# A two-layer transformer on eight cores: the whole program planned anew, with 48 warming products instead of 41

## The chip, the cores and the metric

The kernel runs on all eight cores of one Trainium2 chip (trn2). The metric is device microseconds of the slowest core, the median of several runs. Cores 0 to 3 lie on one die, cores 4 to 7 on the other. In the text, PE is TensorE's matmul side and PEld its weight load, DVE is VectorE, ACT is ScalarE, POOL is GpSimd and SP is SyncE, which issues the transfers here.

## The reference

The input x is 4 sequences of 512 tokens with 256 channels; there are 16 heads of 16 channels. Two layers follow each other, the first conditioned on a vector by its "ada" product, the second by a time embedding that goes through a small SwiGLU network.

```python
# layer 0
ada = silu(cond) @ ada_w.T + ada_b
g1, g2, s1, s2, sh1, sh2 = split(ada, 6)
h = ln(x) * (1 + s1) + sh1
q, k, v = heads(h @ qkv_w.T + qkv_b)          # rope on q and k
x = x + (softmax(q k / 4) v @ proj_w.T + proj_b) * g1
h2 = ln(x) * (1 + s2) + sh2
x = x + (gelu(h2 @ fc1_w.T + fc1_b) @ fc2_w.T + fc2_b) * g2
# layer 1
shift1, scale1, shift2, scale2 = split(swiglu(time_emb @ w_t1 + b_t1) @ w_t2 + b_t2, 4)
h = rmsnorm(x, g1) * (1 + scale1) + shift1
x = x + mha(h)                                # rope on q and k, 16 heads
h = rmsnorm(x, g2) * (1 + scale2) + shift2
x = x + swiglu(h @ w_fc + b_fc) @ w_fo + b_fo
```

## The kernel before, in words

**Tiling.** Two cores share one sequence. A core owns 256 of its 512 tokens, the "own" half, and calls the other 256 the second half. Layer 1 needs keys and values of all tokens, so layer 0 is computed for both halves on each core, and layer 1's queries and MLP for the own half only (`query_halves`, `range(2 - u)`). An attention step handles 4 heads and one half of the queries: steps 0 to 3 are layer 0's own half, 4 to 7 its second half, 8 to 11 are layer 1.

**Attention.** The norm is `stats` on DVE (L1102), the inverse `root` on POOL (L1696), `rows` (DVE L1126 or ACT L1441), then `turn`, a transposition on PE (L795), and `modulate` (ACT L1461). Products for queries and keys are `qk` (L808), taken out of PSUM by `take`; their rope is `cosine`, `sine`, `rotate`; then `high` and `low` split the result, `scatter` (L838) and `place` spread it over the heads. `peaks` (L856) are matmuls that find each query's largest score; `reduce` (DVE L1171) takes the maximum; SP writes its negative as a row beside the queries. `scores` (L877), `exp` (ACT L1524) and `values` (L935) follow, then lanes, inverse, output and back, and `project` (L947). In layer 1 the keys of the own half are searched first and those of the second half later; `half`, `hold`, `factor`, `rescale` and `merge` join the two.

**MLP.** Weights come in 20 chunks of 512 columns through two stage buffers (`load_w`, SP). Each chunk is split into a rounded part and the rest: `high_w` (ACT or DVE) and `low_w` (POOL L1751 or DVE). The input is split likewise (`high_h`, `low_h`), and so are the activations (`high_a`; `low_a`, POOL L1738 or DVE L1339). `up` (L974) and `down` (L997) use three products for each pair of parts. A half's MLP has four `up` and four `down` pieces. After it comes `residual` (DVE L1272).

**Head.** `silu` and `widen` prepare the conditioning vector; `mod_0` (L741) multiplies it by the ada weights into 32 rows, `lift` (L1195) copies the result out of PSUM and `column` (L760) turns it into columns that modulate needs. `gates` (L770) is the ada product for the two gates. `net_1` and `net_2` (L741) are the two products of the time network. `still` (L1019, the piece `calm`) fills the zero tile calm and three more tiles on DVE; the fourth, in ps_o, also counts on the semaphore filling, and `root` (L1691) waits for it, beside its stats.

**Warming.** `warm` (L732) is a 128x512 product of calm with itself into a free PSUM bank. Nothing reads it; `NWARM` (L116) is their number.

**What sets the order.** Each engine executes its instructions in order. The program is a list of 726 pieces, each of one kind and one engine. `natural_order` (L278) lists them; `ORDER` (L291) gives, for each kind, the positions of its pieces in the whole program; `program` (L386) sorts by these, and `whole_program` (L405) lets each engine issue its own pieces in that order. `USUALLY` (L127) names the engine for a kind that could run on more than one, and `ELSEWHERE` (L132) lists the pieces that run on the other. `LOADS` (L122) is the order of the loads on SP. Waits follow from the pieces that each reads; PSUM's six ring banks are dealt out in program order by `places` (L438).

```python
def warm(i):
    rooms("warm", i)
    pe.wait_ge(*done("dve", "calm"))
    nc.tensor.matmul(place("warm", i), calm[:, 0:P], calm[:, :], start=True, stop=True
                     ).then_inc(signal["pe", "warm"], 1)
```

## Time and profile before

| | us |
|---|---|
| median of 3 runs (lowest, highest) | 206.17 (205.8, 206.3) |
| profiled execution | 206.69 |
| its span on the slowest core, core 2 | 204.8 |
| PE busy on core 2 | 176.6 (86%) |
| PEld busy | 122.9 (60%) |
| DVE busy | 147.8 (72%) |
| ACT busy | 104.4 (51%) |
| POOL busy | 60.6 (30%) |

The profile is one execution, seen on core 2. The profiled execution took 206.69 us, of which 204.8 lie between core 2's first and last instruction and 1.9 around them. PE and its weight loads overlap, so their shares are not added. A busy PE need not be a fast one: the granted clock says how fast it was allowed to be. The chain of waits follows the work that ended last back to its start; "issue" in it is time in which an engine waited for nothing that the profile shows.

### The profile page before, as it was taken

To read this page: it belongs to the slowest core of one execution; us is meant where nothing else is said; L and a number is where in the kernel's file an instruction comes from. 1 tells how busy PE (TensorE), PEld (TensorE's weight loads), DVE (VectorE), ACT (ScalarE), POOL (GpSimd) and SP (SyncE) were. 2 spreads that over 40 slices of the span, in tenths; PEclk is the share of its full clock that TensorE was granted. 3 is DMA by queue.
4 is the path that set the end of the run, shared out by engine and by line. 5 is a ranking of instruction groups with operands and counts; after the bars stand their busy time and mean duration, and the time that the engine had idled before them with its cause. 6 is when DMAs were issued, how large, how long until landed. Compare 5 with 4: busy or idle time off the path is not lost.

```text
span 204.8 us, 4202 instructions; the slowest of 8 cores (199.7 to 204.8 us)
## 1 busy us (share of the span) xinstructions
PE 176.6 (86%) x1547; PEld 122.9 (60%) x1547; DVE 147.8 (72%) x297; ACT 104.4 (51%) x151; POOL 60.6 (30%) x68
## 2 busy tenths in 40 slices
PE   7788889888988999999939998879789889489993
PEld 5466644544434456985728987646545444369993
DVE  3668866898989787927485499894889998641652
ACT  2015840546858757888036486054694496051440
POOL 0410167367525112463152630252240022100500
PEclk9999997999999999999996999996999999957999
DMA  4998053401036100010052000021102303000001
GB/s 87 207 345 275 9 157 88 142 8 48 1 105 210 52 4 0 0 55 2 3 192 115 0 3 0 4 65 40 54 4 53 103 5 102 0 0 3 0 3 51
DMA packets 6628, 13.29 MB, mean 65 GB/s; under 512 B 1488, under 2 KB 2000, under 8 KB 6352
## 3 DMA queue, kind: packets, MB, share of 16 engines
q1 hardware_dynamic: 6608, 13.02, 21.6%
q8 instruction: 13, 0.21, 0.4%
q14 instruction: 7, 0.06, 0.1%
HBM read 12.70 MB, written 0.26 MB: 63 GB/s over the span
## 4 chain that ended last, share of the span: by engine, by line
PE 49%; issue 16%; DVE 15%; ACT 7%; POOL 6%; DMA 4%; SPq 1%; DVEq 0%; ACTq 0%; POOLq 0%
PE ring L974 10%; DVE top L1171 9%; PE ps_o L935 7%; PE ps_b L997 7%; PE ring L856 6%; PE ring L808 4%; PE ring L838 4%; DMA wf<-in_w_f 4%; PE ring L877 4%; ACT pr L1524 3%; DVE half_top L1171 2%; PE ring L820 2%; ACT kt L1502 2%; PE ring L770 2%; POOL wl L1751 1%
## 5 line engine op out<-in xcount | busy, mean ns | idle before, releaser
L1524 ACT ACTIVATE pr<-ring 128x1024 f32<-128x1024 f32 x48 | 47.7, 1024 | 23.6 <-PE ring L877 21.4
L1171 DVE TENSOR_REDUCE top<-ring 128x2 fp32r<-128x1024 f32 (+1 forms) x48 | 48.1, 1041 | 6.8 <-PE ring L856 6.5
L1751 POOL TENSOR_TENSOR wl<-stage,wh 128x512 fp32r<-128x512 f32 x15 | 19.7, 1317 | 51.5 <-DVE wh L1372 42.1
L856 PE MATMUL ring<-kt,qt 64*128 64x512 f32 (+1 forms) x128 | 24.4, 412 | 6.2 <-DVE half_top L1171 2.0
L935 PE MATMUL ps_o<-pr,va 128*17 128x256 f32 x384 | 26.8, 382 | 0.9 <-ACT pr L1524 0.8
L856 PEld LDWEIGHTS ring<-kt,qt 64*128 64x128 f32 x128 | 11.3, 187 | 20.2 <-issue 5.6
L877 PE MATMUL ring<-qt,kt 64*128 64x256 f32 x192 | 21.5, 315 | 1.9 <-ACT pr L1524 0.6
L877 PEld LDWEIGHTS ring<-qt,kt 64*128 64x128 f32 x192 | 14.6, 188 | 11.9 <-issue 4.2
L734 PE MATMUL ring<-calm 128*128 128x512 f32 x41 | 16.7, 512 | 2.0 <-DVE calm L1020 1.5
L808 PE MATMUL ring<-hf,wf 128*128 128x256 f32 x56 | 14.7, 412 | 2.3 <-ACT hf L1461 1.3
L974 PE MATMUL ring<-hh,wh 128*128 128x256 f32 x64 | 14.9, 318 | 1.1 <-DVE hh L1280 1.0
L935 PEld LDWEIGHTS ps_o<-pr,va 128*17 128x17 f32 x384 | 8.4, 96 | 10.2 <-issue 5.1
L1473 ACT ACTIVATE raw<-ring,col 128x256 f32<-128x256 f32 x14 | 5.9, 471 | 16.2 <-PE ring L808 16.2
L974 PE MATMUL ring<-hh,wl 128*128 128x256 f32 x64 | 14.1, 305 | 0.0
L808 PEld LDWEIGHTS ring<-hf,wf 128*128 128x128 f32 x56 | 10.9, 202 | 5.1 <-issue 2.5
L1696 POOL TENSOR_TENSOR rstd<-rstd,minus_half 128x2 f32<-128x2 f32 (+1 forms) x9 | 5.8, 651 | 27.5 <-DVE rstd L1109 17.1
L1171 DVE TENSOR_REDUCE half_top<-ring 128x2 fp32r<-128x512 f32 x16 | 10.5, 686 | 4.0 <-PE ring L856 4.0
L974 PEld LDWEIGHTS ring<-hh,wh 128*128 128x128 f32 x64 | 11.2, 214 | 2.5 <-DVE hh L1280 2.0
L997 PE MATMUL ps_b<-wl,act_h 128*128 128x256 f32 x48 | 12.5, 294 | 0.0
L997 PE MATMUL ps_b<-wh,act_h 128*128 128x256 f32 x48 | 11.9, 281 | 0.0
L734 PEld LDWEIGHTS ring<-calm 128*128 128x128 f32 x41 | 8.9, 229 | 4.8 <-DVE calm L1020 1.5
L974 PEld LDWEIGHTS ring<-hh,wl 128*128 128x128 f32 x64 | 11.2, 215 | 0.0
(141 smaller groups left out, 312.2 us busy)
## 6 DMA issues: line engine op xcount, KB each, us to landing
stage<-in_w_split SPq DMA_DIRECT2D x20, 256.0 KB, 2.8
pr<-in_w_ada SPq DMA_DIRECT2D x3, 512.0 KB, 8.1
wf<-in_w_f SPq DMA_DIRECT2D x4, 256.0 KB, 8.4
wf<-in_w_t SPq DMA_DIRECT2D x1, 1024.0 KB, 6.1
wf<-in_w_f SPq DMA_DIRECT2D x1, 1024.0 KB, 5.4
row<-in_rows SPq DMA_DIRECT2D x1, 640.0 KB, 5.7
qt<-top_t SPq DMA_DIRECT2D x40, 1.0 KB
xs<-in_x SPq DMA_DIRECT2D x2, 256.0 KB, 5.9
```

The source lines that it names most:

```text
L734: nc.tensor.matmul(place("warm", i), calm[:, 0:P], calm[:, :], start=True, stop=True).then_inc(signal["pe", "warm"], 1)
L808: last = nc.tensor.matmul(bank[:, f * TH:(f + 1) * TH], w[:, k, c:c + P], hf[:, k, tokens(h)], start=(k == 0), stop=(k == KC - 1))
L838: last = nc.tensor.matmul(to, sel[rows, part, a, first:first + P], src[rows, slot, f, :], start=(n == 0), stop=(n == 3))
L856: last = nc.tensor.matmul(found[:, e, :], qt[rows, qh, g, a, t * P:(t + 1) * P], kt[rows, g, a, keys_of(u, c)], start=True, stop=True)
L877: last = nc.tensor.matmul(pair[:, e, s * TH:(s + 1) * TH], kt[rows, g, a, t * P:(t + 1) * P], qt[rows, qh, g, a, :], start=True, stop=True)
L935: last = nc.tensor.matmul(ps_o[32 * h:32 * h + HD + 1, n % 2, :], va[:, t, QUAD * g + h, :], pr[:, 2 * pr_pair(n, tp) + h // 2, h % 2, s, ...
L974: last = nc.tensor.matmul(dst, wp[:, k, c:c + P], hp[:, k, tokens(h)], start=(first and k == 0), stop=(hp is hl and k == KC - 1), skip_gro ...
L997: last = nc.tensor.matmul(ps_b[:, t * C:(t + 1) * C], ap[:, slot, s, t * P:(t + 1) * P], wp[:, f, :], start=(f == 0 and t == 0 and wp is w2l),
L1171: nc.vector.tensor_reduce(to.rearrange("p (e c) -> p e c", e=2)[:, :, a * TT + t], found_of(n, m, c), AX_X, ALU.max, negate=True).then_inc ...
L1473: ins = nc.scalar.activation(raw[:, slot, f], place("qk", u, op, h)[:, f * TH:(f + 1) * TH], ACT.Identity, bias=col[:, b:b + 1])
L1524: nc.scalar.activation(pr[:, 2 * pr_pair(n, tp) + a].rearrange("p e s t -> p e (s t)"), pair_of("scores", n, m)[:, :, :], ACT.Exp, scale=SCALE
L1751: nc.gpsimd.tensor_tensor(wl[:, chunk_at(c)], stage[c % NSTAGE][:, :], wh[:, chunk_at(c)].bitcast(F32), ALU.subtract).then_inc(signal["poo ...
```

## The change

No piece with data is added or removed. Seven warming pieces are added, several pieces go to another engine, the loads come in another order, and every piece has a new position. Read by engine:

- In the head, DVE begins with the stats of the first half and runs calm second, and the stats and rows of the second half come ahead of the first lift. x1 is loaded third. mod_0's second product stands before the first place pieces.
- Eighteen warming pieces stand ahead of gates, where there were twenty-three; three of them stand between the third scatter and gates, where there was one. Two stand inside layer 0, eleven between its last projection and layer 1's first products, where there were three, and eight behind the last projection and one ahead of the last MLP's up, where there were five and four.
- net_2 stands before the first MLP instead of behind the last projection of layer 0.
- At the boundary of the layers, cosine and low of layer 1's first keys go from POOL to DVE.
- The residual of layer 0's second half follows its MLP's last product directly; scores of step 8 and two peaks are drawn ahead of the second half's q/k product.
- In the second pass over layer 1's keys, high_w 14 and 15 and low_w 14 come to DVE; low_w 15 goes to POOL, and high_w 13 runs ahead of that pass; low_a of the last MLP's last pair goes from DVE to POOL; the second modulate of the last turns goes from ACT to DVE.

```diff
-NWARM = 41
+NWARM = 48
-LOADS = ("x0", "cond", "ada0", "col", "eye", "k0", "x1", "q0", "trig0", "trig1", "proj0", "ada1", "ada2",
-         "row_v", "v0", "grow", "t1", "row", "t2", "w1")
+LOADS = ("x0", "cond", "x1", "ada0", "eye", "col", "k0", "q0", "trig0", "ada1", "ada2", "trig1", "v0", "grow",
+         "t1", "row_v", "proj0", "row", "t2", "w1")
...
-    **{("cosine", *at): "pool" for at in ((0, 0, 1), (1, 1, 0))},
+    **{("cosine", *at): "pool" for at in ((0, 1, 1), (0, 0, 1))},
...
-    **{("high_w", *at): "dve" for at in ((0,), (1,), (2,), (7,), (8,), (10,), (13,), (17,), (18,))},
+    **{("high_w", *at): "dve" for at in ((1,), (7,), (8,), (11,), (13,), (14,), (15,), (17,), (18,))},
...
-    **{("lift", *at): "dve" for at in ((0,), (1,))},
-    **{("low", *at): "dve" for at in ((0, 1, 0), (0, 0, 0), (0, 1, 1), (1, 0, 0))},
-    **{("low_a", *at): "dve" for at in ((0, 0, 2), (0, 0, 3), (0, 1, 1), (0, 1, 2), (1, 0, 1), (1, 0, 2), (1, 0, 3))},
+    **{("lift", *at): "dve" for at in ((0,),)},
+    **{("low", *at): "dve" for at in ((0, 1, 0), (0, 0, 0), (0, 1, 1), (1, 1, 0), (1, 0, 0))},
+    **{("low_a", *at): "dve" for at in ((0, 0, 1), (0, 1, 0), (1, 0, 1), (1, 0, 2))},
...
-    **{("low_w", *at): "dve" for at in ((10,), (11,), (15,), (16,), (19,))},
-    **{("modulate", *at): "dve" for at in ((0, 0, 0, 2), (0, 1, 0, 2), (0, 1, 1, 2), (1, 0, 1, 0))},
+    **{("low_w", *at): "dve" for at in ((0,), (8,), (9,), (14,), (19,))},
+    **{("modulate", *at): "dve" for at in ((0, 0, 0, 2), (0, 1, 1, 2), (1, 0, 1, 1), (1, 1, 0, 1))},
...
-    ("dve", "calm"): (0,),
-    ("pe", "warm"): (1, 2, 3, 4, 6, 7, 11, 13, 14, 15, 16, 21, 24, 27, 35, 38, 46, 51, 57, 67, 81, 85, 94, 128,
-        399, 400, 402, 475, 504, 508, 601, 667, 674, 678, 680, 681, 682, 685, 687, 690, 696),
+    ("dve", "calm"): (2,),
+    ("pe", "warm"): (3, 4, 7, 9, 11, 13, 16, 17, 20, 29, 36, 39, 57, 77, 78, 91, 92, 98, 126, 179, 292, 301,
+        389, 390, 391, 394, 396, 398, 400, 404, 406, 409, 410, 481, 487, 517, 544, 659, 675, 678, 680, 685,
+        688, 689, 690, 693, 696, 701),
...
-    ("pe", "mod_0"): (29, 92),
-    ("any", "lift"): (30, 99, 126, 386),
-    ("pe", "column"): (31, 104, 136, 387),
+    ("pe", "mod_0"): (24, 51),
+    ("any", "lift"): (26, 52, 113, 328),
+    ("pe", "column"): (32, 61, 137, 397),
...
-    ("pe", "gates"): (107,),
+    ("pe", "gates"): (99,),
...
-    ("pe", "net_2"): (385,),
+    ("pe", "net_2"): (323,),
...
-    ("dve", "stats"): (17, 36, 284, 392, 394, 477, 479, 676, 686),
-    ("pool", "root"): (18, 37, 285, 393, 395, 480, 484, 677, 688),
-    ("any", "rows"): (20, 45, 304, 397, 403, 486, 492, 679, 689),
-    ("pe", "turn"): (33, 48, 305, 398, 406, 491, 494, 683, 691),
+    ("dve", "stats"): (1, 21, 297, 386, 387, 489, 495, 683, 684),
+    ("pool", "root"): (8, 22, 304, 392, 399, 492, 500, 686, 687),
+    ("any", "rows"): (12, 23, 308, 395, 401, 493, 501, 691, 695),
+    ("pe", "turn"): (27, 37, 317, 403, 405, 502, 504, 697, 699),
...
-    ("pe", "qk"): (39, 42, 63, 68, 415, 416, 499),
+    ("pe", "qk"): (40, 41, 62, 72, 413, 420, 511),
...
-    ("pe", "scatter"): (64, 74, 87, 176, 431, 442, 535),
+    ("pe", "scatter"): (68, 74, 86, 163, 427, 442, 541),
...
-    ("pe", "project"): (274, 282, 364, 384, 663, 672),
-    ("dve", "residual"): (283, 390, 391, 473, 478, 673, 675, 722, 724),
+    ("pe", "project"): (281, 291, 379, 384, 667, 677),
+    ("dve", "residual"): (296, 383, 385, 483, 486, 681, 682, 729, 730),
...
-    ("pe", "up"): (318, 320, 333, 335, 409, 417, 419, 429, 697, 699, 705, 708),
+    ("pe", "up"): (327, 330, 334, 335, 416, 425, 429, 437, 704, 707, 712, 716),
...
-    ("any", "low_a"): (340, 345, 366, 367, 414, 445, 448, 462, 704, 707, 715, 719),
-    ("pe", "down"): (346, 351, 378, 379, 435, 447, 457, 463, 711, 716, 718, 720),
+    ("any", "low_a"): (345, 346, 372, 377, 443, 455, 457, 471, 709, 721, 724, 727),
+    ("pe", "down"): (352, 366, 373, 378, 444, 458, 469, 480, 711, 723, 725, 728),
```

## Rows read from the trace of the kernel before

**Rows 1.** Cores: span from first to last instruction, mean granted clock.

```profile
core 1: 199.7 us, clock 0.982
core 2: 204.8 us, clock 0.956
```

**Rows 2.** The page's 40 slices, core 2: TensorE's granted clock in tenths.

```profile
PEclk9999997999999999999996999996999999957999
```

**Rows 3.** Windows, core 2: busy PE, PEld, DVE, ACT, POOL (instructions), PEclk, DMA share, GB/s.

```profile
30.00:33.00 3.00, 3.00 (x6) 0.78 (x4) 2.05 (x6) 0.00 (x0) 0.84 (x1) 0.50 0.48 171
108.50:111.50 3.00, 2.92 (x14) 2.52 (x13) 1.92 (x3) 2.30 (x3) 1.27 (x1) 0.50 0.19 74
139.00:142.00 3.00, 3.00 (x11) 1.99 (x11) 0.32 (x1) 0.32 (x1) 1.12 (x1) 0.50 0.00 1
180.00:186.00 6.00, 5.01 (x22) 4.35 (x21) 1.68 (x3) 2.54 (x5) 0.00 (x0) 0.50 0.01 3
80.00:100.00 20.00, 19.84 (x202) 15.42 (x195) 12.19 (x24) 14.55 (x20) 9.07 (x7) 1.00 0.05 15
```

**Rows 4.** Windows of core 1, same columns, the first and last of those stretches.

```profile
29.00:32.00 3.00, 3.00 (x12) 1.36 (x12) 2.96 (x7) 0.00 (x0) 0.43 (x1) 1.00 0.68 172
177.00:183.00 6.00, 4.82 (x37) 4.36 (x36) 1.99 (x4) 3.47 (x7) 0.00 (x0) 1.00 0.01 3
```

**Rows 5.** Timeline of the head, core 2: start, duration, engine, line, instruction, idle before.

```profile
0.91 0.48 DVE L1020 MEMSET calm<- 128x512 f32 x1 [0.91 <-PEq L1824]
...
1.72 0.48 DVE L1023 MEMSET ps_o<- 128x512 f32 x1
...
4.61 0.75 DVE L1102 BATCH_NORM_STATS2 stats_t<-xs 128x6 f32<-128x256 f32 x2 [2.40 <-DMA xs<-in_x]
...
5.92 0.72 POOL L1696 TENSOR_TENSOR rstd<-rstd,minus_half 128x2 f32<-128x2 f32 x1 [4.95 <-DVE rstd L1109]
...
6.68 0.74 DVE L1126 TENSOR_SCALAR xn<-xs,mv,rstd 128x256 f32<-128x256 f32 x2 [0.55 <-POOL rstd L1696]
...
8.48 0.29 DVE L1195 COPY lifted<-ring 128x128 f32<-128x128 f32 x1 [0.77 <-PE ring L741]
...
10.94 1.99 PE L808 MATMUL ring<-hf,wf 128*128 128x256 f32 x8 [0.76 <-DMA wf<-in_w_f]
```

**Rows 6.** Chain of waits, boundary of the layers: start, duration, engine, output, line.

```profile
114.65 1.80 POOL turned L1656
...
118.06 1.61 POOL low L1724
...
122.11 0.70 DVE low L1325
```

**Rows 7.** Chain of waits from the second half's MLP to the end.

```profile
129.41 1.61 PE ps_b L997 x12
...
131.99 0.41 DVE xs L1272
...
138.40 3.24 PE ring L808 x8
...
182.39 13.55 PE ring L974 x96
```

**Rows 8.** Timeline of PE at net_2, core 2.

```profile
101.98 1.07 PE L741 MATMUL ring<-wf,thin 128*32 128x256 f32 x16
```

**Rows 9.** Timeline of the last turns and the last MLP, core 2.

```profile
180.34 0.63 PE L795 MATMUL ring<-eye,xn 128*128 128x128 f32 x2
...
187.14 0.30 PEld L974 LDWEIGHTS ring<-hh,wh 128*128 128x128 f32 x2
...
189.98 0.30 PEld L974 LDWEIGHTS ring<-hh,wh 128*128 128x128 f32 x2
```

**Rows 10.** Lines, shapes apart: the low_a pieces that POOL ran, last-MLP form.

```profile
L1738 POOL TENSOR_TENSOR act_l<-sines,act_h 128x512 fp32r<-128x512 f32 x1 | 1.3, 1284 | 12.2 <-ACT act_h L1600 12.2
```

**Rows 11.** Windows of core 6, in the last MLP, columns as in rows 3.

```profile
194.00:198.00 4.00, 4.00 (x32) 4.00 (x32) 1.75 (x4) 1.81 (x4) 0.00 (x0) 0.81 0.00 0
```

More of the change, by code:

```diff
@@ L151 @@
+    **{("sine", *at): "dve" for at in ((0, 1, 0), (0, 1, 1), (1, 1, 0), (1, 0, 0), (1, 1, 1))},
+    **{("take", *at): "dve" for at in ((1, 1, 1),)},
 }
@@ new lines @@
+    ("pe", "mod_0"): (24, 51),
+    ("any", "lift"): (26, 52, 113, 328),
+    ("pe", "column"): (32, 61, 137, 397),
+    ("dve", "mod_0"): (33, 81),
+    ("pe", "gates"): (99,),
+    ("dve", "gates"): (101,),
+    ("pool", "gate_bias"): (211,),
+    ("pool", "gate_proj"): (261,),
+    ("pe", "net_1"): (112,),
+    ("dve", "net_1"): (142,),
+    ("act", "net_gate"): (167,),
+    ("dve", "net_gate"): (318,),
+    ("pe", "net_2"): (323,),
+    ("dve", "net_2"): (402,),
+    ("dve", "stats"): (1, 21, 297, 386, 387, 489, 495, 683, 684),
@@ new lines @@
+    ("pool", "root"): (8, 22, 304, 392, 399, 492, 500, 686, 687),
+    ("any", "rows"): (12, 23, 308, 395, 401, 493, 501, 691, 695),
+    ("pe", "turn"): (27, 37, 317, 403, 405, 502, 504, 697, 699),
+    ("any", "modulate"): (34, 38, 319, 407, 408, 503, 505, 698, 700),
+    ("any", "bias"): (242, 273, 359, 434, 679, 718),
+    ("pe", "qk"): (40, 41, 62, 72, 413, 420, 511),
+    ("any", "take"): (42, 43, 63, 73, 414, 421, 522),
+    ("any", "cosine"): (45, 53, 64, 111, 417, 432, 523),
+    ("any", "sine"): (47, 56, 67, 119, 415, 431, 530),
@@ new lines @@
+    ("any", "low_a"): (345, 346, 372, 377, 443, 455, 457, 471, 709, 721, 724, 727),
+    ("pe", "down"): (352, 366, 373, 378, 444, 458, 469, 480, 711, 723, 725, 728),
+    ("dve", "half"): (475, 497, 507, 543),
+    ("sp", "half_row"): (494, 510, 529, 565),
+    ("any", "hold"): (537, 568, 586, 611),
+    ("pe", "factor"): (616, 617, 633, 657),
+    ("act", "factor"): (623, 637, 638, 662),
+    ("any", "rescale"): (625, 641, 658, 663),
+    ("dve", "merge"): (630, 645, 660, 669),
+    ("dve", "gated"): (706, 714, 715, 722),
@@ L383 @@
+    ("sp", "store"): (731, 732),
 }
```

115 lines of the change are left out of this document (47 added, 68 removed), and 25 rows, old and new, of the table ORDER.

## The prediction

> **What bounds the kernel now.** I read the cores first, then the row of slices, the windows by stage, the chain of waits, and the timeline where the chain turns. The cores [rows 1] are spread: 199.7 us on core 1, 204.8 on core 2, the same program, and the quickest has the higher mean clock. The slices [rows 2] show four dips of TensorE's granted clock on core 2: near slice 6, at 21 and 22, near 27, and at 36 and 37. The windows [rows 3] say what they are: stretches at 0.50, the lower of the two levels (1.2 instead of 2.4 GHz), in each of which PE is busy, so that its work takes twice as long. Core 1 ran the first and the last of these stretches at 1.00 [rows 4]. Each fall came after PE had been short of work: before the gate product, at the boundary of the layers, at the second half of layer 1's norm, and before the last MLP. Between the dips the kernel is bound by full engines (PE is busy 19.84 of 20 us in 80:100 [rows 3]) and, at the turns, by chains that go through DVE, POOL and ACT one piece at a time [rows 5, 6, 7].
>
> **The change, part by part.** Instructions with data stay the same; seven warming products are added, many pieces change engine, and all queues get a new order. I price it where the chain turns.
>
> *Head.* DVE's queue now begins with stats of the first half, and calm comes second. Stats waits for x0, so calm, its three other memsets and every warming piece wait for it too. It began at 4.61 and ran until the root, which took over at 5.92 [rows 5]. Calm's four memsets run from 0.91 to 1.72 + 0.48 = 2.20, 1.29 us; they stood in idle time, and that cover is gone. The root on POOL waits for the last of them (filling), so it starts near 5.92 + 1.29 = 7.2 and ends after its 0.72; rows adds 0.74: 8.7; widen some 0.4 (queued behind rows): 9.1. Then DVE has stats (5.92 - 4.61 = 1.3), the root's wait (0.7) and rows (0.7) of the second half ahead of lift: 2.7, so lift starts at 11.8 where it started at 8.48. What follows (column, mod_0, modulate, first q/k product) kept 10.94 - 8.48 = 2.5 us and keeps it: first product at 14.3, 3.3 us later. Given back: the second half's turn is already done, which I put at 0.5, as mod_0 and column of the second group now stand there. x1 is issued ahead of ada0 and k0, which land later for it, but before 14 us. I take **+2.8**, between +1.3 (calm alone) and +3.3.
>
> *Gate product.* Three warming pieces now stand from the third scatter to the gate product, where there was one, and mod_0's second product left this stretch. The window 30:33 has PE 3.00 us busy at 0.50; at the upper level half comes back, **-1.5**, bounds -1.5 and 0. I take it, as core 1 kept 1.00 there.
>
> *Rest of layer 0.* net_2, 1.07 us on PE [rows 8], moves from behind the last projection to before the first MLP. Its old place lay beside DVE's residual, the new one is in a stretch where PE is full. Cost between 0 (in a gap) and 1.07: **+0.5**.
>
> *Boundary of the layers.* Between the last projection and the first product of the next stage stand eleven warming pieces where there were three; they stand in idle time, and the one row of the fall (PE 2.92 busy in 108.5:111.5) sets the price at 0 to -1.46. Seven of them run off at once and leave PE idle again until the turn, so I take half, -0.7. Then the layer's key rope: cosine and low were POOL's, 1.80 and 1.61 on the chain [rows 6]; on DVE a piece of that size takes 0.70. That is 2.0 less on this chain, but PE had other products meanwhile, and low_w 9 (0.7) now stands ahead of low on DVE. Bounds -2.0 and 0, taken -0.9. Together **-1.6**. The root no longer waits behind POOL's low_w 9, but rows of the other norm comes to DVE in exchange; I count nothing for either, one covering the other.
>
> *Second half of layer 1's norm.* The last product of the MLP ends at 129.41 + 1.61 = 131.02, but the residual starts at 131.99 [rows 7], behind a reduction that waited for that product's successors. The new order lets the residual follow directly: -0.97. The q/k product behind it took 3.24 us in the third fall; with the scores of step 8 and two peaks pulled forward into the thin stretch I expect it at the upper level, half: -1.6. Together **-2.6**, bounds -1.0 (clock falls again) and -2.6.
>
> *Second pass over the keys.* On DVE, high_w 14, high_w 15 and low_w 14 come between the reductions, high_w 13 and low_w 15 leave: one cast more. A subtraction of that size took 0.70 [rows 6], and a cast reads one operand less: **+0.4**, bounds 0 and +0.7, since reductions hold DVE there.
>
> *Tail.* The warming pieces between the two turns move ahead of both: turn two took 0.63 behind them at 0.50 [rows 9], now some 0.4, -0.2; the second modulate goes from ACT to DVE, -0.1. The MLP's four up products took 13.55 us [rows 7]; at the upper level the start-to-start is 189.98 - 187.14 = 2.84 [rows 9], four are 11.4: -2.2 if the clock is kept. Eight pieces after the last projection and one before up stand against five and four, so an idle stretch stays right ahead of up; I take half, -1.1. The last low_a goes from DVE (0.70) to POOL, 1.28 [rows 10], in front of the last product: +0.4, as part is covered by the product's first two thirds. low_w 19 and 18 swap places with the roots and fit in the waits for them. Together **-1.0**, bounds +0.4 and -2.5.
>
> **Sum:** 2.8 - 1.5 + 0.5 - 1.6 - 2.6 + 0.4 - 1.0 = -3.0. The profiled execution took 206.69, so it would take 203.7; the median, 206.17, lies 0.5 below it, so **203.2**.
>
> **Rivals.**
> A, slower: the warming pieces run off in clumps as soon as the queue reaches them, and the clock falls on the slowest core in all four places. Then the clock's terms are gone (1.5 + 0.7 + 1.6 + 1.1 = 4.9) and the head's 2.8 stands: 203.2 + 4.9 = 208.1. It decides from the point where a second fall is not removed. For it: idle stretches do stay at the boundary and before up. Against it: core 1 missed two or three falls with fewer pieces [rows 4].
> B, no change: it falls at the gate product and at the second norm still (1.5 + 1.6): 206.3.
> C, faster: all cores keep the clock everywhere, and DVE and PE absorb half of the head: 203.2 - 0.7 - 1.1 - 1.4 = 200.0. For it: there are more pieces in three of four places.
> D, slower: a lower clock under load. Core 6 was granted 0.81 in 194:198 [rows 11], in the dense last MLP; there 4 us lose 0.8. If all cores stream that MLP at 0.81, some 11.4 + 5.7 (four down products at half an up each) = 17.1 us take 17.1 x 0.235 = 4.0 more: 207.2. Against it: core 2's rows at 187 to 190 are at the full pace. The Trainium skill, "TensorE: Matmul & The Clock Gate", Part 1, says that a peak-current limit takes a whole die to 13/16 of the clock once three of its cores run dense matmuls, and holds it while the load lasts; that speaks against a change that keeps cores dense together. By that rule the MLP would take the 4.0 us; the trace agrees in the level but shows it on that core for a few us only.
> That the change does not do what it says is A.
>
> **How the numbers follow.** Forecast 0.42 (its own range 201.8 to 205.1), C 0.16, B 0.15, A 0.17, D 0.10. Faster is forecast and C, 0.58; within 0.3% (0.6 us, about what a measurement of this kernel can tell from no change) is B, 0.15; slower is A and D, 0.27. The range goes from C's 200.0 up past D to A, 208.1; half of C and half of A lie outside it, 0.17.
>
> **What would show it.** Right: first warming piece after 5 us, first q/k product near 14, first reduction some 3 us late; no 0.50 near the gate product and in the second norm's q/k product; the residual directly behind the MLP's last product; up products at 2.84 from the first or second on. Wrong: 0.50 stretches of 6 us before the last MLP on most cores, a head later than 14.5, PE with new gaps between 45 and 75 us, or 0.81 throughout the last MLP.

## The result, and the profile after

The changed kernel took 209.69 us (median of 4 runs, 209.41 to 211.29), the kernel before 206.13 in runs beside it. The ratio is 1.0191, 95% interval 1.0125 to 1.0257: slower, where 203.2 was forecast, and above the range, which ended at 208.1. The profiled execution took 211.29 us. Lines of the changed kernel stand four below those of the kernel before (L974 is L978).

In the profile after, the cores (span, mean granted clock) and the row of slices of core 0, the slowest, are these. In four of the runs below (e9, e10, e12, e13) whole dies were granted 0.81 for most of the program, in the kernel before too; of those runs I read only stages, where the upper level was granted, and no total.

```profile
core 0: 209.4 us, clock 0.949
...
core 2: 207.0 us, clock 0.967
...
core 4: 205.4 us, clock 0.983
```

```profile
PEclk9999999999799999999999999999559999966999
```

The row has three dips on core 0: slice 11 (in layer 0), 29 and 30 (behind the second norm) and 36 and 37 (before the last MLP). The spread of the cores is as before, but the quickest core is now at 205.4, where it was at 199.7 [rows 1]: the loss is common to all cores, so it is not a matter of the one that fell most often.

To find where it arose, I took for each core the end of the same product in both traces and averaged the difference over the eight cores. "So far" is that sum, "stage" what the stage added.

| up to the end of | forecast, stage | measured, so far | measured, stage |
|---|---|---|---|
| the first q/k product | +2.8 | +3.1 | +3.1 |
| the gate product | -1.5 | +1.7 | -1.5 |
| the last projection of layer 0 | +0.5 | +5.1 | +3.4 |
| the last scatter of layer 1's keys | -4.2 | +3.2 | -1.9 |
| the last projection | +0.4 | +2.8 | -0.4 |
| the program | -1.0 | +4.6 | +1.8 |

The sum, +4.6, is also what the slowest core of the profiled executions shows (204.8 to 209.4). It is more than the 3.6 between the medians, as the profiled execution was the longest of the four. The gate product's -1.5 is not the forecast's: before, only two cores fell there, and on the six others the stage is shorter too, by 0.9 to 1.4 us. Two peaks and their reductions, which stood ahead of that product, stand behind it now and are paid in the next stage.

**The head.** Timeline of core 2, beside [rows 5]:

```profile
4.15 0.75 DVE L1106 BATCH_NORM_STATS2 stats_t<-xs 128x6 f32<-128x256 f32 x2 [4.15 <-DMA xs<-in_x]
5.43 0.48 DVE L1024 MEMSET calm<- 128x512 f32 x1
...
6.24 0.48 DVE L1027 MEMSET ps_o<- 128x512 f32 x1
6.88 0.71 POOL L1700 TENSOR_TENSOR rstd<-rstd,minus_half 128x2 f32<-128x2 f32 x1 [5.90 <-DVE ps_o L1027]
7.62 0.73 DVE L1130 TENSOR_SCALAR xn<-xs,mv,rstd 128x256 f32<-128x256 f32 x2 [0.63 <-POOL rstd L1700]
8.58 0.74 DVE L1106 BATCH_NORM_STATS2 stats_t<-xs 128x6 f32<-128x256 f32 x2
...
11.64 0.28 DVE L1199 COPY lifted<-ring 128x128 f32<-128x128 f32 x1
...
14.08 3.69 PE L812 MATMUL ring<-hf,wf 128*128 128x256 f32 x16 [0.71 <-DVE hf L1392]
```

The fills wait behind stats, the root waits for the fill of ps_o (its releaser says so), and lift starts at 11.64 behind the second half's stats: all as forecast, and the first product starts at 14.08 where 14.3 was forecast.

**The clock and the tail.** Windows of core 2 (columns as in [rows 3]): the boundary, the second norm and the last turns. Then the timeline of the last turns.

```profile
109.50:112.50 3.00, 2.52 (x10) 2.01 (x11) 2.71 (x10) 0.00 (x0) 1.56 (x2) 0.50 0.00 0
141.30:143.30 2.00, 2.00 (x12) 1.51 (x10) 1.62 (x3) 1.64 (x2) 0.79 (x1) 1.00 0.37 89
181.00:187.00 6.00, 4.15 (x17) 3.68 (x18) 2.68 (x5) 1.26 (x1) 0.68 (x1) 0.50 0.01 3
```

```profile
178.53 0.55 POOL L1700 TENSOR_TENSOR rstd<-rstd,minus_half 128x1 f32<-128x1 f32 x1 [4.12 <-DVE rstd L1119]
...
179.36 0.68 DVE L1356 TENSOR_TENSOR wl<-stage,wh 128x512 fp32r<-128x512 f32 x1
179.52 0.93 POOL L1700 TENSOR_TENSOR rstd<-rstd,minus_half 128x1 f32<-128x1 f32 x1 [0.45 <-DVE rstd L1119]
...
180.43 1.26 POOL L1755 TENSOR_TENSOR wl<-stage,wh 128x512 fp32r<-128x512 f32 x1
180.49 1.34 DVE L1133 TENSOR_SCALAR xn<-xs,rstd 128x256 f32<-128x256 f32 x1 [0.44 <-POOL rstd L1700]
...
181.89 0.69 PE L799 MATMUL ring<-eye,xn 128*128 128x128 f32 x2 [1.77 <-DVE xn L1133]
```

The clock fell at the second norm on four cores before and on one after (core 0 fell a little later). At the boundary it fell on all eight before and on seven after, before the last MLP on seven before and on all eight after. In the tail, rows took 1.34 us, from 0.06 after POOL began its weight subtraction to 0.14 after that ended, and the second root took 0.93 where the first took 0.55. The second turn starts 2.2 us after the first (179.67 on that core), where it came 1.2 after it before. There rows stood beside no subtraction of POOL; core 2 of the kernel before:

```profile
179.17 0.44 PE L795 MATMUL ring<-eye,xn 128*128 128x128 f32 x2 [1.86 <-ACT xn L1441]
...
179.60 0.35 DVE L1129 TENSOR_SCALAR xn<-xs,rstd 128x256 f32<-128x256 f32 x1 [0.66 <-PE ring L795]
```

Of the tail's 1.8 us, 1.1 lie ahead of the first up product, which starts 7.2 us after the last projection's end instead of 6.1, nothing in the first two up products, and 0.6 behind them (12.1 us instead of 11.5, in the mean of the cores).

### The profile page after: what moved, and what is told of

It reads as the page before. It is cut to its first block and busy times, and to the rows that moved or that the text cites. A ratio compares the mean times of both kernels' runs of the same rounds, so it can differ in the third digit from the quotient of the medians.

```text
span 209.4 us, 4217 instructions; the slowest of 8 cores (205.4 to 209.4 us)
## 1 busy us (share of the span) xinstructions
PE 179.9 (86%) x1554; PEld 124.3 (59%) x1554; DVE 147.5 (70%) x297; ACT 102.8 (49%) x148; POOL 63.1 (30%) x71
## 5 line engine op out<-in xcount | busy, mean ns | idle before, releaser
L1175 DVE TENSOR_REDUCE top<-ring 128x2 fp32r<-128x1024 f32 (+1 forms) x48 | 48.6, 1042 | 10.5 <-PE ring L860 10.3
L860 PE MATMUL ring<-kt,qt 64*128 64x512 f32 (+1 forms) x128 | 25.0, 424 | 5.4 <-ACT pr L1528 2.0
L939 PE MATMUL ps_o<-pr,va 128*17 128x256 f32 x384 | 29.2, 407 | 0.2
L738 PE MATMUL ring<-calm 128*128 128x512 f32 x48 | 19.6, 497 | 6.5 <-DVE calm L1024 5.8
L881 PE MATMUL ring<-qt,kt 64*128 64x256 f32 x192 | 22.9, 331 | 1.3 <-ACT pr L1528 0.5
L738 PEld LDWEIGHTS ring<-calm 128*128 128x128 f32 x48 | 9.9, 216 | 10.0 <-DVE calm L1024 5.8
L978 PE MATMUL ring<-hh,wh 128*128 128x256 f32 x64 | 14.7, 315 | 1.2 <-DVE hh L1284 1.2
L1465 ACT ACTIVATE hf<-ring,mod 128x256 f32<-128x256 f32 (+1 forms) x10 | 4.7, 517 | 21.3 <-PE ring L799 21.3
L812 PE MATMUL ring<-hf,wf 128*128 128x256 f32 x56 | 13.5, 387 | 1.2 <-DVE hf L1392 0.7
L1700 POOL TENSOR_TENSOR rstd<-rstd,minus_half 128x2 f32<-128x2 f32 (+1 forms) x9 | 6.2, 690 | 26.3 <-DVE rstd L1113 11.9
L978 PE MATMUL ring<-hh,wl 128*128 128x256 f32 x64 | 13.8, 299 | 0.0
L978 PEld LDWEIGHTS ring<-hh,wh 128*128 128x128 f32 x64 | 11.1, 210 | 2.2 <-issue 1.9
L812 PEld LDWEIGHTS ring<-hf,wf 128*128 128x128 f32 x56 | 10.2, 190 | 3.3 <-issue 1.9
L1001 PE MATMUL ps_b<-wh,act_h 128*128 128x256 f32 x48 | 11.9, 280 | 0.0
L1293 DVE SCALAR_TENSOR_TENSOR sines<-ring,col,val 128x256 f32<-128x256 f32 x8 | 3.5, 479 | 11.6 <-ACT val L1576 11.5
```

What stands on the lines that cost most here:

```text
L812: last = nc.tensor.matmul(bank[:, f * TH:(f + 1) * TH], w[:, k, c:c + P], hf[:, k, tokens(h)], start=(k == 0), stop=(k == KC - 1))
L860: last = nc.tensor.matmul(found[:, e, :], qt[rows, qh, g, a, t * P:(t + 1) * P], kt[rows, g, a, keys_of(u, c)], start=True, stop=True)
L881: last = nc.tensor.matmul(pair[:, e, s * TH:(s + 1) * TH], kt[rows, g, a, t * P:(t + 1) * P], qt[rows, qh, g, a, :], start=True, stop=True)
L939: last = nc.tensor.matmul(ps_o[32 * h:32 * h + HD + 1, n % 2, :], va[:, t, QUAD * g + h, :], pr[:, 2 * pr_pair(n, tp) + h // 2, h % 2, s, ...
L978: last = nc.tensor.matmul(dst, wp[:, k, c:c + P], hp[:, k, tokens(h)], start=(first and k == 0), stop=(hp is hl and k == KC - 1), skip_gro ...
L1001: last = nc.tensor.matmul(ps_b[:, t * C:(t + 1) * C], ap[:, slot, s, t * P:(t + 1) * P], wp[:, f, :], start=(f == 0 and t == 0 and wp is w2l),
```

## The experiments

Each run is given by its ratio to the kernel before with its interval, and by what it did to the stages, in the same means over the cores ("so far" as in the table). The diffs are against the changed kernel, in e17 against the kernel before, and are cut to the lines that show the edit; positions that only shift are left out.

### The head

**e1: the fills first.**

```diff
-    ("dve", "calm"): (2,),
+    ("dve", "calm"): (0,),
...
-    ("dve", "stats"): (1, 21, 297, 386, 387, 489, 495, 683, 684),
+    ("dve", "stats"): (2, 21, 297, 386, 387, 489, 495, 683, 684),
```

> The changed kernel with the zero tile's fills first on DVE's queue again, all else as changed. Theory (the head's 3.1 us come from the queue on DVE): the root starts at 5.4 instead of 6.8 us, rows, second stats and lift come 1.4 us earlier, the first q/k product at 12.6 instead of 14.0; the whole program 1.3 us shorter, 208.4. Rival (stats and rows of the second half ahead of lift hold the head by themselves, or PE takes the gain back in layer 0): first product at 13.5 or later, 209.3 or more.

Ratio 1.0167 (1.0084 to 1.0250). DVE did what the theory said: rows started at 5.61 instead of 7.62 on core 2, lift at 10.26 instead of 11.64. But the first product ended as late as in the changed kernel, +3.2 in the mean. Timeline and window of PE, core 2:

```profile
8.62 1.08 PE L745 MATMUL ring<-pr,val 128*32 128x128 f32 x16 [3.15 <-DMA pr<-in_w_ada]
...
10.40 0.78 PE L738 MATMUL ring<-calm 128*128 128x512 f32 x1
```

```profile
9.00:13.00 4.00, 3.73 (x29) 2.75 (x20) 2.67 (x8) 0.47 (x2) 1.89 (x8) 0.63 0.95 239
```

The nine warming products now ran off by 5.5 us, PE waited 3.15 us for the ada weights, and the clock was granted at 0.63 in the mean of 9:13. It fell so on five of the eight cores. The three that kept it (0, 3 and 4) ended the first product only 0.3 us earlier in the mean, so the fall alone does not explain it. The rival's result, for a reason that neither had.

**e13: the fills first, and six more warming products ahead of the ada product.**

```diff
-NWARM = 48
+NWARM = 54
...
-    ("dve", "calm"): (2,),
+    ("dve", "calm"): (0,),
...
-    ("pe", "mod_0"): (24, 51),
+    ("pe", "mod_0"): (30, 57),
```

> The changed kernel with the zero tile's fills first on DVE and six more warming products ahead of the first ada product, loads as changed. Theory (with the fills first the warming ran off at 5.7 us and the clock fell before the first products, which ate the gain): the first q/k product takes 2.0 us again and starts at 12.5 to 13.5, by the landing of the ada weights; it ends 0.5 to 1.2 us earlier than in the changed kernel: 208.5 to 209.2. Rival (only the weights' landing holds the head): it ends as late as in the changed kernel, 15.9.

On the four cores that kept the upper level (0, 1, 4, 5) the first product started at 12.4, 11.9, 12.5 and 11.9 and ended 1.2 to 2.5 us earlier than in the changed kernel, the gate product 1.2 to 2.5 earlier, the last projection of layer 0 1.2 to 2.5. Window of core 1:

```profile
6.00:9.00 3.00, 3.00 (x27) 2.02 (x25) 2.12 (x9) 0.00 (x0) 1.23 (x2) 1.00 0.91 159
```

On these cores the theory holds: the late fills cost about 1.7 us. But e14, whose program is the same up to the gate product, ended the first product only 0.6 us earlier in the mean of its eight cores. PE waited 1.1 to 3.1 us for the ada weights there, and 0 to 0.9 on these four cores. So what the fills cost depends on when the weights land, and lies between 0.6 and 1.7 us here.

**e2: the whole old head** (order, engines and loads up to the gate product).

```diff
-NWARM = 48
+NWARM = 53
-LOADS = ("x0", "cond", "x1", "ada0", "eye", "col", "k0", "q0", "trig0", "ada1", "ada2", "trig1", "v0", "grow",
-         "t1", "row_v", "proj0", "row", "t2", "w1")
+LOADS = ("x0", "cond", "ada0", "col", "eye", "k0", "x1", "q0", "trig0", "trig1", "proj0", "ada1", "ada2",
+         "row_v", "v0", "grow", "t1", "row", "t2", "w1")
...
-    ("dve", "calm"): (2,),
+    ("dve", "calm"): (0,),
...
-    ("pe", "mod_0"): (24, 51),
+    ("pe", "mod_0"): (29, 92),
...
-    ("pe", "turn"): (27, 37, 317, 403, 405, 502, 504, 697, 699),
+    ("pe", "turn"): (33, 48, 322, 408, 410, 507, 509, 702, 704),
```

> The changed kernel with the whole head, up to the gate product, in the order, on the engines and with the loads of the kernel before. Theory (the stages add up): the gate product ends 1.9 us earlier in the mean of the cores, two peaks and a reduction more are done by then, and 2.0 to 2.5 us come out at the end, 207.4. The clock falls after the gate product on one or two cores again, which costs them 1.5. Rival (layer 0 is bound by another engine that takes the gain back): the end moves by less than 1 us, 208.8 or more.

Ratio 1.0063 (1.0016 to 1.0109): 2.6 us of the 3.9 that 1.0191 means. First product +0.5, last projection of layer 0 +2.8 (was +5.1), end +2.6 (was +4.6). The theory holds; the head is worth 2 us at the end.

**e4: three pieces of the old head in the new one** (fills first, old order of loads in the new slots, second half's stats and rows behind the first turn; the lines of LOADS are those of e2's diff).

```diff
-    ("dve", "calm"): (2,),
+    ("dve", "calm"): (0,),
...
-    ("dve", "stats"): (1, 21, 297, 386, 387, 489, 495, 683, 684),
+    ("dve", "stats"): (2, 32, 297, 386, 387, 489, 495, 683, 684),
...
-    ("any", "rows"): (12, 23, 308, 395, 401, 493, 501, 691, 695),
+    ("any", "rows"): (12, 34, 308, 395, 401, 493, 501, 691, 695),
```

> The changed kernel with three things of the old head and no more: the zero tile's fills first on DVE, the loads in the old order, and stats, root and rows of the second half behind the first group's modulate (its turn behind the first q/k product). Theory (the head's 3.1 us are these three together: the fills alone only moved the wait to the ada and key weights, which land later behind x1): the first q/k product starts at 11 to 11.5 instead of 13.9, and 1.5 to 2 us come out at the end, about 207.9. Rival (the new order of the rest of the head is what costs): first product at 12.5 or later, end within 1 us of the changed kernel.

Ratio 1.0696 (1.0640 to 1.0751). The first product started at 10.5 to 12.6 and ended +2.4. The large loss came later: the values' first product ended at 45.8 to 47.4 us, where it ended at 36.4 to 37.5. The old order in the new slots brought loads late that layer 0 needs; which of them was not followed, and the run does not test the theory.

### Layer 0

**e3: layer 0 in the old order and on the old engines**, from the gate product to its last projection, with net_2 behind that projection again and three warming pieces fewer.

```diff
-NWARM = 48
+NWARM = 45
...
-    ("pe", "net_2"): (323,),
+    ("pe", "net_2"): (380,),
...
-    ("pe", "turn"): (27, 37, 317, 403, 405, 502, 504, 697, 699),
+    ("pe", "turn"): (27, 37, 300, 401, 403, 500, 502, 694, 696),
...
-    ("pe", "up"): (327, 330, 334, 335, 416, 425, 429, 437, 704, 707, 712, 716),
+    ("pe", "up"): (313, 315, 328, 330, 414, 423, 427, 435, 701, 704, 709, 713),
```

> The changed kernel with layer 0 from the gate product to its last projection in the order and on the engines of the kernel before; the second product of the time network goes behind that projection again, and three warming pieces in the stretch are left out. Theory (PE is full there, so each product placed in it and each change between kinds of product costs its time): the stretch takes 69 us instead of 72.3, and 2.5 to 3.3 us come out at the end, since 1.0 us of the time network's product returns at the boundary in part; 206.8. Rival (only the moved pieces count, warming 1.2 and the time network's product 1.0, and the order costs nothing): the stretch takes 70.1, the end 207.9 to 208.3.

Ratio 1.0124 (1.0044 to 1.0205). The last projection +3.3 (was +5.1), the end +3.3 (was +4.6). So the head's 3.1 us reach that projection whole, and layer 0's own part is 1.8; 1.3 of it reach the end. The stretch took 70.5 to 70.6 us, between the theory's 69 and the changed kernel's 72.3 and near the rival's 70.1; but the rival's cause, the moved pieces alone, does not hold (e12).

**e12: only the time network's product and two warming pieces out of layer 0.**

```diff
-NWARM = 48
+NWARM = 46
...
-    ("pe", "net_2"): (323,),
+    ("pe", "net_2"): (381,),
```

> The changed kernel with the time network's second product and its lift behind the last projection of layer 0 again, and the two warming pieces inside layer 0 left out; order and engines of layer 0 stay. Theory (PE is full in that stretch, each product placed there costs what it takes): the stretch from the gate product to the projection is 1.5 to 1.7 us shorter; at the boundary 0.3 to 0.6 of it go again, 1.0 come out: 208.7. Rival (the order of the pieces costs the time, not these three): the stretch shortens by less than 0.7.

On cores 4 and 5, which kept the upper level, the stretch from the gate product to the last projection is 72.04 us on both; in the changed kernel it is 72.32 on both. These pieces cost 0.3, not 1.6. Windows of core 4, the changed kernel and then e12:

```profile
79.00:92.00 13.00, 13.00 (x127) 9.06 (x124) 9.42 (x20) 9.72 (x16) 4.25 (x4) 1.00 0.04 13
```

```profile
79.00:92.00 13.00, 11.84 (x110) 8.57 (x112) 9.47 (x19) 9.87 (x15) 4.74 (x4) 1.00 0.02 6
```

With the pieces out, PE is idle for the time that they took. A PE that is busy throughout was not the bound here: part of its work filled waits. The rival holds.

**e16: the old engines in the new order of layer 0.**

```diff
-    **{("high_h", *at): "act" for at in ((0, 0), (0, 1))},
+    **{("high_h", *at): "act" for at in ((0, 1),)},
...
-    **{("low_a", *at): "dve" for at in ((0, 0, 1), (0, 1, 0), (1, 0, 1), (1, 0, 2))},
+    **{("low_a", *at): "dve" for at in ((0, 0, 2), (0, 0, 3), (0, 1, 0), (1, 0, 1), (1, 0, 2),)},
...
-    **{("output", *at): "pool" for at in ((1,), (3,))},
+    **{("output", *at): "pool" for at in ((1,), (7,),)},
```

> The changed kernel in its own order throughout, with the fifteen pieces of layer 0 that changed engine between the gate product and the last projection on their old engines. Theory (the order of the pieces makes layer 0 longer: attention's scores and values of the next steps stand ahead of the norm of the first MLP, whose chain is then late): the stretch stays at 72 us or gets longer, no gain at the end. Rival (the engines make it: splits of the activations on POOL at the end of the chain): the stretch shortens by 1 us or more, end 208.5 or less.

Ratio 1.0565 (1.0521 to 1.0608). The last projection went from +5.1 to +13.4. The engines alone do not bring layer 0 back; in the new order the old ones are much worse. Order and engines were planned together, and e3 shows what the two cost together.

### The tail

**e5: everything behind the last projection in the old order and on the old engines.**

```diff
-    ("dve", "stats"): (1, 21, 297, 386, 387, 489, 495, 683, 684),
+    ("dve", "stats"): (1, 21, 297, 386, 387, 489, 495, 683, 693),
...
-    ("any", "rows"): (12, 23, 308, 395, 401, 493, 501, 691, 695),
+    ("any", "rows"): (12, 23, 308, 395, 401, 493, 501, 686, 696),
...
-    ("pe", "turn"): (27, 37, 317, 403, 405, 502, 504, 697, 699),
+    ("pe", "turn"): (27, 37, 317, 403, 405, 502, 504, 690, 698),
```

> The changed kernel with everything behind the last projection in the order and on the engines of the kernel before. Theory (the tail's chain is longer by the two weight subtractions around the second rows, and the last low part of the activations is slower on POOL): from the projection's end to the first product of the last MLP 6.2 us instead of 7.3, the MLP 0.5 shorter, 208.0 in all. Rival (the clock is low there anyway, and an earlier start only moves work into the slow stretch): 208.9 or more.

Ratio 1.0106 (1.0038 to 1.0173). The end +3.4 (was +4.6). From the last projection on it won 2.2 us, but the last projection itself came 1.0 later (+3.8, was +2.8), since POOL's subtraction 18 now stood ahead of it. Timeline of core 2:

```profile
174.38 1.26 POOL L1755 TENSOR_TENSOR wl<-stage,wh 128x512 fp32r<-128x512 f32 x1
174.61 1.32 DVE L1253 TENSOR_TENSOR scaled<-lanes,rden 128x256 f32<-128x256 f32 x1
```

The same line took 0.42 at 174.57 in the changed kernel, on the same core, with no subtraction beside it. The blocked instruction shows as a long one, not as an idle engine. Behind the second up product the last MLP took 11.4 us again instead of 12.1.

**e6: both subtractions behind the second rows in the order.**

```diff
-    ("any", "low_w"): (84, 85, 103, 153, 154, 264, 288, 351, 364, 423, 440, 474, 520, 527, 573, 599, 632, 655,
-        692, 694),
+    ("any", "low_w"): (84, 85, 103, 153, 154, 264, 288, 351, 364, 423, 440, 474, 520, 527, 573, 599, 632, 655, 694,
+        695),
```

> The changed kernel with only the weight subtractions 18 (POOL) and 19 (DVE) moved behind the second rows of the last norm. Theory (rows on DVE took 1.35 us instead of 0.35 because it stood still while POOL subtracted, and the root before it 0.93 instead of 0.55 because DVE did): the second rows takes 0.35 again, the second turn starts 1.4 us earlier, the last MLP 1.0 to 1.4 earlier; as the clock is low there, half to all of it comes out: 208.3 to 209.0. Rival (rows was long for another reason, the wait for the first turn or the tile's length): rows stays above 1 us and the end does not move, 209.7.

Ratio 1.0154 (1.0093 to 1.0215), end +4.5: no gain. The second root took 0.55 again, as DVE's subtraction was gone from beside it, but rows still took 1.34: a later place in the order does not hold POOL back, which had nothing else to do and began its subtraction at once, again 0.07 us ahead of rows. The edit did not do what it was meant to.

**e9: subtraction 18 ahead of the last projection, 19 behind rows.**

```diff
-    ("any", "low_w"): (84, 85, 103, 153, 154, 264, 288, 351, 364, 423, 440, 474, 520, 527, 573, 599, 632, 655,
-        692, 694),
+    ("any", "low_w"): (84, 85, 103, 153, 154, 264, 288, 351, 364, 423, 440, 474, 520, 527, 573, 600, 633, 656, 666,
+        695),
```

> The changed kernel with weight subtraction 18 on POOL done before the last projection (one bias piece earlier to make room) and subtraction 19 on DVE behind the second rows, so that no subtraction runs on POOL while DVE has rows. Theory (DVE's rows stands still while POOL subtracts): rows takes 0.35 instead of 1.35 and the root before it 0.55 instead of 0.93, the second turn starts 1.4 us earlier than in the changed kernel, counted from the last projection; 0.7 to 1.4 come out at the end, 208.3 to 209.0. Rival (rows is long for a reason of its own): 1.3 us as before, no gain.

Timeline and window of core 6, one of the two at the upper level:

```profile
178.95 0.55 POOL L1700 TENSOR_TENSOR rstd<-rstd,minus_half 128x1 f32<-128x1 f32 x1 [0.45 <-DVE rstd L1119]
...
179.53 0.35 DVE L1133 TENSOR_SCALAR xn<-xs,rstd 128x256 f32<-128x256 f32 x1 [0.66 <-PE ring L799]
...
179.94 0.44 PE L799 MATMUL ring<-eye,xn 128*128 128x128 f32 x2 [0.41 <-DVE xn L1133]
```

```profile
181.00:187.00 6.00, 5.23 (x44) 5.26 (x45) 2.14 (x5) 1.86 (x4) 0.00 (x0) 1.00 0.01 3
```

Rows takes 0.35, the root 0.55, the second turn comes 0.84 after the first (179.10). And the clock did not fall before the last MLP on either core: its first product took 3.1 us, where it took 4.8 on both in the changed kernel. From the last projection's end to the last product's end the two cores took 23.7 us instead of 27.1 and 27.0. The theory holds, and the gain is larger than forecast, as the shorter wait also spared the clock. It did so on most cores, not on all: on the other six the second turn came as early, and on two of them (1 and 3) that product still took 4.4 and 4.6 us. The Trainium skill, "SBUF — State Buffer", section "SBUF: two separate sides", says that DVE, with some of its instructions, and GpSimd share one pair of ports as an exclusive lock, and that the loser stands still for the whole instruction; the trace agrees in the main (0.35 alone, 1.34 beside a subtraction of 1.26), though rows ended 0.14 us after the subtraction in the changed kernel, sooner than its own 0.35.

### The clock

**e7: twenty more warming products**, eight at the boundary of the layers, twelve in the last norm.

```diff
-NWARM = 48
+NWARM = 68
...
-    ("pe", "turn"): (27, 37, 317, 403, 405, 502, 504, 697, 699),
+    ("pe", "turn"): (27, 37, 317, 408, 413, 510, 512, 708, 716),
```

> The changed kernel with twenty more warming products: eight between the last projection of layer 0 and the two turns behind it, twelve between the last projection and the last MLP. Theory (the clock falls because PE stands idle there): the stretches at 0.50 near 110 and 181 vanish on most cores, the first two products of the last MLP take 2.8 us each instead of 4.8 and 3.1, 2 to 2.5 us come out: 207.4. Rival (warming products in clumps do not hold it, or they only delay the turns): the clock falls all the same, 209.7 to 210.5.

Ratio 1.0197 (1.0155 to 1.0239). In the tail the theory holds: no core fell before the last MLP, and from the last projection to the end it won 2.0 us (from +4.5 to +4.3; the changed kernel went from +2.8 to +4.6). At the boundary it does not: six cores still fell, and the two turns came 2.3 and 2.7 us later than in the changed kernel. Timeline of core 3, with the first turn:

```profile
108.04 0.74 DVE L1131 TENSOR_SCALAR xn<-xs,mv,rstd 128x256 f32<-128x256 f32 x2
...
110.96 0.16 DVE L1090 SCALAR_TENSOR_TENSOR mod<-small,col 128x2 f32<-128x2 f32 x1
...
111.18 0.66 PE L800 MATMUL ring<-eye,xn 128*128 128x128 f32 x4 [3.34 <-DVE mod L1090]
```

Rows was done at 108.78, yet the turn waited until the time network's columns were read: the ring's PSUM banks are dealt out in program order, the added products took banks, and the turn got the bank of column 3, whose reader is late. A warming product has no reader, but it moves everyone's bank.

**e10: the twelve of the tail alone.**

```diff
-NWARM = 48
+NWARM = 60
...
-    ("pe", "turn"): (27, 37, 317, 403, 405, 502, 504, 697, 699),
+    ("pe", "turn"): (27, 37, 317, 403, 405, 502, 504, 700, 708),
```

> The changed kernel with twelve more warming products in the last norm alone: three ahead of the first turn, six ahead of the second, three ahead of the last MLP. Theory (the last fall of the clock comes from PE's idle time there): no stretch at 0.50 near 181 on any core, the first product of the last MLP takes 3.1 us instead of 4.9, 2.0 us come out: 207.7. Rival (the slowest core is slow for what it lost earlier, the tail's gain does not reach the end): 209 or more.

Its total is not read (see the result). No core fell to 0.50 before the last MLP: the first up product took 3.1 us on all eight, where it took 4.6 to 5.5 in the changed kernel. The eight cores had been granted 0.81 until 18 us before that product, and the upper level from there on. With e7 that is the same finding.

**e17: the kernel before with seventeen more warming products, and nothing else changed.**

```diff
-NWARM = 41
+NWARM = 58
...
-    ("pe", "turn"): (33, 48, 305, 398, 406, 491, 494, 683, 691),
+    ("pe", "turn"): (33, 48, 305, 406, 414, 499, 502, 697, 705),
...
-    ("pe", "up"): (318, 320, 333, 335, 409, 417, 419, 429, 697, 699, 705, 708),
+    ("pe", "up"): (318, 320, 333, 335, 417, 425, 427, 437, 714, 716, 722, 725),
```

> The kernel before, order and engines untouched, with seventeen more warming products: eight between the last projection of layer 0 and the turn behind it, six ahead of the first of the last two turns, three ahead of the last MLP. Theory (PE's idle time alone decides the clock there): no 0.50 near 106 and 178 on most cores, the last MLP's first two products 2.2 us shorter together, 203.5 to 204.5. Rival (warming products cost elsewhere, by PSUM banks or by the cores' common limit on the clock, or the slowest core falls at the second norm all the same): 205.5 or more.

Ratio 0.9853 (0.9820 to 0.9887), 203.68 us: the fastest of all. At the boundary no core fell to 0.50 and it won 1.0 us; from the last projection to the end it won 1.8. At the second norm, where nothing was added, three cores still fell. Windows of core 0, the last turns and the last MLP:

```profile
178.00:184.00 6.00, 5.53 (x43) 5.05 (x43) 1.75 (x4) 2.91 (x5) 0.00 (x0) 1.00 0.02 3
191.00:196.00 5.00, 5.00 (x40) 5.00 (x40) 2.26 (x4) 2.10 (x4) 0.00 (x0) 0.82 0.01 3
```

The second row is rival D's clock: all four cores of die 0 were granted 0.81 for 6.5 to 7.7 us of the last MLP. From the start of the third up product to the end of the last product core 0 took 12.20 us, core 6, at the upper level, 11.52: a price of 0.7. The Trainium skill, "TensorE: Matmul & The Clock Gate", Part 1, has this limit fall on a die as a whole; this trace agrees, as all four cores of die 0 had it and none of die 1; the kernel before does not, where near 194 only cores 6 and 7 of die 1 had it [rows 11] and core 4 was granted 1.00 in the same window with PE busy throughout. The same place says that the limit is held while the load lasts, from which rival D's 4.0 us came; here it began at the end of the up products, and what was left of the MLP was short.

### Putting parts together

**e8: old head, layer 0 and tail, new middle.**

```diff
-NWARM = 48
+NWARM = 50
...
-    ("pe", "net_2"): (323,),
+    ("pe", "net_2"): (385,),
...
-    ("pe", "turn"): (27, 37, 317, 403, 405, 502, 504, 697, 699),
+    ("pe", "turn"): (33, 48, 305, 406, 408, 505, 507, 692, 700),
```

> Head, layer 0 up to its last projection, and everything behind the last projection as in the kernel before; between the two projections as in the changed kernel (weight subtraction 18 ahead of the last projection, one bias piece earlier). Theory (the stages add up, and the changed kernel gained 2.3 us between these two projections): 206.2 less 2.3, 203.9. Rival (the gain there was only work that the changed kernel had done earlier, or waiting that a later start saves): 206 or more.

Ratio 0.9973 (0.9941 to 1.0004): about the same as before, 205.46. The middle won 1.0 up to the last projection in the profiled execution, not 2.3; the rest of the changed kernel's gain there was time lost earlier. The rival is nearer.

**e15: e8 with thirteen more warming products.**

```diff
-NWARM = 48
+NWARM = 63
...
-    ("pe", "turn"): (27, 37, 317, 403, 405, 502, 504, 697, 699),
+    ("pe", "turn"): (33, 48, 305, 409, 413, 511, 513, 701, 710),
```

> The mixed program of before (head, layer 0 and tail old, the middle new) with thirteen more warming products: five at the boundary of the layers, one ahead of the second norm's turn, seven between the last projection and the last MLP. Theory (idle time of PE makes the clock fall, and warming there holds it): no 0.50 near 177, fewer near 106, 1.5 to 2.5 us less than the mixed program: 203.0 to 204.0. Rival (only the slowest core counts and it falls elsewhere, as at the second norm): 205 or more.

Ratio 0.9904 (0.9871 to 0.9937), 204.78: better than e8, less than expected, and behind e17, which keeps the old order throughout. No core fell before the last MLP; die 0 was granted 0.81 in that MLP here too, which cost its cores 0.6 to 0.9 us.

**e14: three parts of the change undone together** (fills and six warming products; layer 0; the two subtractions).

```diff
-NWARM = 48
+NWARM = 51
...
-    ("dve", "calm"): (2,),
+    ("dve", "calm"): (0,),
...
-    ("pe", "net_2"): (323,),
+    ("pe", "net_2"): (386,),
...
-    ("pe", "turn"): (27, 37, 317, 403, 405, 502, 504, 697, 699),
+    ("pe", "turn"): (33, 43, 306, 407, 409, 506, 508, 700, 702),
```

> The changed kernel with three things undone together: the fills first on DVE with six more warming products in the head; layer 0 from the gate product to its last projection in the old order and on the old engines; the two last weight subtractions out of the way of the last rows. Theory (the parts add up): 1.7 from the head, 1.3 from layer 0 and 2 to 3 from the tail, where the clock also stays up once the second turn comes early: 203.5 to 205. Rival (something that none of them holds, as the boundary, costs the rest): 206.5 or more.

Ratio 0.9995 (0.9967 to 1.0023): the whole loss is gone. Rows took 0.35 on all cores; from the last projection to the end it went from +1.3 to +0.4. So the three parts hold the net loss. But the forecast of 203.5 to 205 was missed: 206.78 us lies in the rival's range. The head brought 0.6 us, not 1.7 (see e13), and the clock still fell before the last MLP on cores 0, 1 and 2, of which 0 and 2 are the slowest of the profiled execution. That the parts add up is not shown.

## Why the prediction was wrong

**The head** was right in place and size: +2.8 forecast, +3.1 measured. Its cause was half right: the fills explain 0.6 to 1.7 us, according to when the ada weights land and whether warming bridges the wait for them (e1, e13, e14). Only the whole old head, loads and all, brings the first product back to +0.5 (e2).

**The gate product** gave the forecast's -1.5, but by luck: the term was the clock, which only two cores had lost, and the six others gained by the two peaks that now come later.

**Rest of layer 0** is the first step that failed: "+0.5", for net_2 alone. I priced the one product that moved and took a busy PE for the bound; the order and engines of all other pieces were put at nothing. The stage took 3.4 more. With the old order and engines back it took 1.6 more (e3), with the old head back 2.5 more (e2). So the new order and engines of the stretch cost some 1.8 to 2.5, and work that the new head had put off 0.9 to 1.6; net_2 with two warming pieces has only 0.3 in it (e12). Four warming pieces stand in this stretch, not two as the list of the change says, where one stood. The new order starts the first MLP later: its first up product ends 6.8 us later in the mean. That its norm's chain is what is late is argued, not shown: which pieces of the order do it stays open.

**The boundary and the second norm** were forecast at -4.2 and gave -1.9. Split at the last product of layer 0's MLP, the boundary gave +0.5 instead of -1.6, with three more peaks done by then, and the second norm -2.4 instead of -2.6. The eleven warming pieces did not hold the clock at the boundary: seven cores still fell. What the key rope on DVE brought was not followed by itself. In the second norm the residual gave its 0.9: it starts 0.04 us after the MLP's last product, where it started 0.96 after it. The clock was kept on seven cores, as forecast, but the q/k product won only 0.4 in the mean instead of 1.6: on core 2 it went from 3.24 us to 1.99, not to half, and before only four cores had lost the clock there. I priced core 2, which had. The rest of the -2.4 was not forecast, so that its size is partly luck. Only the two peaks were pulled ahead of that product; the scores of step 8 stood ahead of it before too.

**The tail** is the step with the wrong sign: -1.0 forecast, +1.8 measured. The sentence that failed is "low_w 19 and 18 swap places with the roots and fit in the waits for them". They do not fit: each stood beside an instruction of the other engine that could not run with it, rows (1.34 for 0.35) and root (0.93 for 0.55); the second turn came late, and the clock fell on all eight cores, so that the 1.1 forecast for the clock did not come either (e6, e9). Moving the two subtractions out of the way took 3.3 and 3.4 us out of the tail on the two cores read in e9. The last low_a on POOL was forecast at +0.4; the part of the MLP that has it took 0.6 more, which e5 undid together with other pieces.

**The rivals.** The time was nearest to A's 208.1 (chance 0.17), but not by A's mechanism: the clock was kept in two of its four places. The boundary's and the tail's clock went as A said, and e17 shows that filling the idle time there keeps it. C needed the clock kept in all places, which happened on none of the eight cores. D did not come: no core of the changed kernel's profile was granted 0.81. Where it came in the last MLP of e15 and e17, it cost 0.6 to 0.9 us.

## What to carry to other kernels

Price a new plan by the stretch, not by the pieces that moved: ask of every moved instruction what runs beside it on the other engines, and look whether DVE and POOL work on large tiles at once. Fill idle time of PE where a clock falls before planning anew; here seventeen more warming products in the old order won 1.5%, and the new plan with seven more lost 1.9%. An added product without a reader still takes a PSUM bank, so see whose bank the next real product then gets.

## What was not expected of the hardware

An instruction held up by another engine counts as busy in the profile: rows at 1.34 us and an output at 1.32 have the wait inside their busy time, not as idle time before them. And seventeen products of zeros that no one reads made the kernel before 1.5% faster, as they stand where PE had nothing else to do (e17).
